# Gate columns beside the context in the readout, and an unsplit fourth chunk in the score product

**Trace summary.** How to read it: one execution, slowest core, us unless ns; L and a number is a source line. 1 busy time by engine, 2 the same in 40 slices (tenths; PEclk the granted TensorE clock), 3 DMA queues, 4 the chain that set the end, 5 groups by cost and what they waited for, 6 DMA issues and landing times.

```text
span 417.6 us, 9498 instructions
## 1 busy us (share of the span) xinstructions
PE 383.1 (92%) x2079; PEld 289.3 (69%) x2080; DVE 303.3 (73%) x1087; ACT 195.9 (47%) x453; POOL 223.9 (54%) x455
## 2 busy tenths in 40 slices
PE   1879999999999999999999999868999999999990
PEld 1656876876777777777787677546777777777760
DVE  2487888888888888888888889765785565555540
ACT  2366667667667666676676766511111111111110
POOL 8223655555565565555555665373655555555520
PEclk9999999999999999999999999988999999999996
DMA  7575687678677678678668664153445444444410
GB/s 183 148 187 145 171 220 179 173 193 210 159 202 205 156 181 225 161 184 224 163 184 221 167 179 130 48 123 77 123 138 152 151 137 134 124 139 152 144 51 0
DMA packets 31237, 65.20 MB, mean 156 GB/s; under 512 B 11306, under 2 KB 11918, under 8 KB 31216
## 3 DMA queue, kind: packets, MB, share of 16 engines
q1 hardware_dynamic: 24592, 48.38, 44.8%
q0 software_dynamic: 6624, 16.58, 12.8%
HBM read 49.62 MB, written 17.12 MB: 160 GB/s over the span
## 4 chain that ended last, share of the span: by engine, by line
PE 70%; DVE 12%; issue 6%; DMA 5%; ACT 4%; SPq 1%; POOL 1%; POOLq 0%; DVEq 0%; ACTq 0%
PE read_ps L1123 9%; PE score_ps L1162 8%; PE score_ps L1163 8%; PE score_ps L1164 8%; PE score_ps L1089 7%; PE ctx_ps L1069 6%; PE score_ps L1090 5%; PE score_ps L1091 5%; DVE ctxT_lo L956 5%; DVE st L754 4%; PE ctx_ps L1144 3%; ACT xnT_hi L677 3%; PE prob_ps L1078 3%; PE prob_ps L1101 2%; DMA ctx_sb<-mid_rows,take 2%
## 5 line engine op out<-in xcount | busy, mean ns | idle before, releaser
L1123 PE MATMUL read_ps<-ctx_sb,prT 125*112 125x512 f32 x186 | 100.4, 627 | 0.0
L956 DVE TENSOR_TENSOR ctxT_lo<-ctx_ps,ctxT_hi 128x375 fp32r<-128x375 f32 x128 | 66.3, 539 | 17.1 <-ACT ctxT_hi L638 17.0
L644 ACT ACTIVATE ctxT_hi<-ctx_ps 128x512 fp32r<-128x512 f32 x35 | 21.0, 599 | 104.1 <-PE ctx_ps L1144 104.1
L522 POOL DMA_INDIRECT token_list<-pay,pos x32 | 32.3, 1010 | 59.5 <-DVE pos L876 54.4
L1162 PE MATMUL score_ps<-w_hi,ctxT_hi 128*128 x140 | 59.7, 426 | 1.6 <-DVE ctxT_lo L895 1.6
L638 ACT ACTIVATE ctxT_hi<-ctx_ps 128x375 fp32r<-128x375 f32 x128 | 55.0, 483 | 6.1 <-PE ctx_ps L1069 5.2
L1069 PE MATMUL ctx_ps<-ident,ctx_sb 125*128 125x125 f32 x384 | 54.3, 277 | 2.7 <-DVE ctxT_lo L956 1.4
L1163 PE MATMUL score_ps<-w_hi,ctxT_lo 128*128 x140 | 56.1, 401 | 0.0
L1164 PE MATMUL score_ps<-w_lo,ctxT_hi 128*128 x140 | 56.0, 400 | 0.0
L592 POOL DMA_INDIRECT ctx_sb<-mid_rows,take x35 | 34.6, 988 | 36.6 <-DVE ctx_sb L914 33.6
L914 DVE SCALAR_TENSOR_TENSOR ctx_sb<-score_ps,li,ctx_sb 128x512 f32<-128x512 f32 x35 | 26.3, 750 | 35.3 <-PE score_ps L1165 35.3
(11 more groups left out here) (142 smaller groups left out, 771.5 us busy)
## 6 DMA issues: line engine op xcount, KB each, us to landing
ctx_sb<-in_ctx SPq DMA_DIRECT2D x32, 672.0 KB
w_raw<-in_L_ffn_W SPq DMA_DIRECT2D x32, 256.0 KB, 4.5
x_sb<-in_x SPq DMA_DIRECT2D x32, 224.0 KB, 3.1
mid_rows<-x SPq DMA_DIRECT2D x32, 224.0 KB, 2.3
ctx_sb<-in_ctx SPq DMA_DIRECT2D x32, 78.0 KB
li<-token_list SPq DMA_DIRECT2D x35, 2.0 KB, 1.7
ctx_sb<-mid_rows,take POOLq DMA_INDIRECT x35, 3.4
out_rows<-ctx_sb,put POOLq DMA_INDIRECT x35, 2.9
```

The lines of the kernel that those rows point to most:

```text
L956: dve.tensor_tensor(ctxT_lo[:, k, 0:M], ctx_ps[k % 2][:, 0:M], ctxT_hi[:, k, 0:M].bitcast(F32), ALU.subtract).then_inc(ctxT_ok, 1)
L1123: last = pe.matmul(read_out_of(j)[0:S, :], weights_of(j)[:, c, 0:S], ctx_sb[0:MP, j.slot(4), c, :], start=(c == 0), stop=(c == MC - 1))
```

**Starting point.**

| | before |
|---|---|
| median of 3 runs | 419.44 us (419.42 to 421.4) |
| the profiled execution's own time | 419.59 us |
| its span in the profile | 417.6 us |
| PE (TensorE matmul) busy | 383.1 us, 92% |
| PEld (weight load) busy | 289.3 us, 69% |
| DVE (VectorE) busy | 303.3 us, 73% |
| ACT (ScalarE) busy | 195.9 us, 47% |
| POOL (GpSimd) busy | 223.9 us, 54% |
| chain that ended last | PE 70%, DVE 12%, issue 6%, DMA 5%, ACT 4% |
| mean granted TensorE clock | 0.984 |

**Reference program.**

```python
# cross attention, xn = layernorm(x)
scores  = einsum('bsd,bmd->bsm', xn, ctx) / sqrt(D)
attn    = softmax(where(mask, scores, -1e30))
x       = x + tanh(g_xattn) * einsum('bsm,bmd->bsd', attn, ctx)   # zero where no context row is valid
# experts, xn = layernorm(x)
probs   = softmax(xn @ Wg)                                        # 8 experts
onehot  = one_hot(argmax(probs))
y       = einsum('bsh,ehd->bsed', xn, W) + b
out     = x + tanh(g_ffn) * einsum('bsed,bse->bsd', y, onehot * probs)
```

**Patch.** In the context buffer, 120 columns (SE) are put ahead of each row's 512. The turned weights are written there instead of to `prT`, so the eight gate columns lie next to the context columns. The two readout matmuls of a chunk become one of the gate columns and the first 256 context columns and one of the last 256; their results lie at both sides of a PSUM bank boundary, so that the readout is still one contiguous piece. The last batch no longer has its own place for weights and readout. In the score product, chunk `k = 3` is kept in full float32 (`xnT_full`, `ctxT_full`) and multiplied once, in place of the three fp32r matmuls; VectorE's `ctxT_lo` for that chunk goes away, and a copy of x's fourth transposed chunk is added. `ones`, `unused` and the mask's first buffers move into the end of `w_lo`.

```diff
+    HALF = D // 2
+    KS = KC - 1
...
-        ctx_sb = sb("ctx_sb", [P, 4, MC, D])
+        ctx_sb = sb("ctx_sb", [P, 4, MC, SE + D])
...
-        xnT_hi = sb("xnT_hi", [P, KC, SE], F32R)
-        xnT_lo = sb("xnT_lo", [P, KC, SE], F32R)
-        ctxT_hi = sb("ctxT_hi", [P, KC, MG], F32R)
-        ctxT_lo = sb("ctxT_lo", [P, KC, MG], F32R)
+        xnT_hi = sb("xnT_hi", [P, KS, SE], F32R)
+        xnT_lo = sb("xnT_lo", [P, KS, SE], F32R)
+        xnT_full = sb("xnT_full", [P, SE])
+        ctxT_hi = sb("ctxT_hi", [P, KS, MG], F32R)
+        ctxT_lo = sb("ctxT_lo", [P, KS, MG], F32R)
+        ctxT_full = sb("ctxT_full", [P, MG])
...
-        read_ps = ps("read_ps")
+        read_both = stack.enter_context(nc.psum_tensor("read_both", [P, 1024], F32))
+        read_a, read_b = read_both[0:S, 512 - HALF - E:512], read_both[0:S, 512:512 + HALF]
+        read_ps, pg_ps = read_both[0:S, 512 - HALF:512 + HALF], read_both[0:S, 512 - HALF - E:512 - HALF]
...
             # ScalarE, ctx_part
-                act.activation(ctxT_hi[:, k, 0:M], ctx_ps[k % 2][:, 0:M], ACT.Copy).then_inc(ctxT_hi_ok, 1)
+                if k < KS:
+                    act.activation(ctxT_hi[:, k, 0:M], ctx_ps[k % 2][:, 0:M], ACT.Copy).then_inc(ctxT_hi_ok, 1)
+                else:
+                    act.activation(ctxT_full[:, 0:M], ctx_ps[k % 2][:, 0:M], ACT.Copy).then_inc(ctxT_full_ok, 1)
...
             # ScalarE, turned_weights
-                if j.at_least(1) and weights_of(j) is prT:
-                    act.wait_ge(read_mm, j.times(1))
-                act.activation(weights_of(j)[:, :, :].rearrange("p c s -> p (c s)"), prob_ps[0:MP, 0:MC * SE], ACT.Copy
-                               ).then_inc(prT_ok, 1)
+                if j.at_least(4):
+                    act.wait_ge(read_mm, j.times(1, -3))
+                act.activation(ctx_sb[0:MP, j.slot(4), :, 0:SE],
+                               prob_ps[0:MP, 0:MC * SE].rearrange("p (c s) -> p c s", c=MC), ACT.Copy).then_inc(prT_ok, 1)
...
             # VectorE, batch
-                if soon.within(B):
-                    low_part(soon, 3)
             # VectorE, turned_x
+                dve.tensor_copy(xnT_full[:, 0:S], xT_ps[:, KS * S:KC * S]).then_inc(xnT_full_ok, 1)
...
             # TensorE, scores
-                pe.wait_ge(ctxT_ok, j.times(4, 4))
-                for k in range(KC):
+                pe.wait_ge(xnT_full_ok, j.times(1, 1))
+                pe.wait_ge(ctxT_ok, j.times(KS, KS))
+                pe.wait_ge(ctxT_full_ok, j.times(1, 1))
+                for k in range(KS):
                     pe.matmul(score_ps[a][0:SE, 0:MG], xnT_hi[:, k, :], ctxT_hi[:, k, :], start=(k == 0), stop=False)
                     pe.matmul(score_ps[a][0:SE, 0:MG], xnT_lo[:, k, :], ctxT_hi[:, k, :], start=False, stop=False)
                     pe.matmul(score_ps[a][0:SE, 0:MG], xnT_hi[:, k, :], ctxT_lo[:, k, :], start=False, stop=False)
+                pe.matmul(score_ps[a][0:SE, 0:MG], xnT_full[:, :], ctxT_full[:, :], start=False, stop=False)
...
             # TensorE, read_out
-                pe.matmul(pg_ps, weights_of(j)[:, c, 0:S], weights_of(j)[:, c, S:SE], start=(c == 0), stop=(c == MC - 1))
-                last = pe.matmul(read_out_of(j)[0:S, :], weights_of(j)[:, c, 0:S], ctx_sb[0:MP, j.slot(4), c, :],
-                                 start=(c == 0), stop=(c == MC - 1))
+                turned = ctx_sb[0:MP, j.slot(4), c, :]
+                pe.matmul(read_a, turned[:, 0:S], turned[:, S:SE + HALF], start=(c == 0), stop=(c == MC - 1))
+                last = pe.matmul(read_b, turned[:, 0:S], turned[:, SE + HALF:], start=(c == 0), stop=(c == MC - 1))
```

More of the change, by code:

```diff
@@ L153, in build @@
         ident = sb("ident", [P, P])
-        ones = sb("ones", [P, P])
         ones_bf = sb("ones_bf", [P, P], BF16)
@@ L166, in build @@
         tile_row = sb("tile_row", [1, TILES - EARLY])
-        unused = sb("unused", [P, FILL, 4])
         zeros = sb("zeros", [1, P])
@@ L172, in build @@
         w_lo = sb("w_lo", [P, E * KC * D], F32R)
+        late = w_lo[:, (B - 2) * D:B * D]
+        unused = late[:, 0:FILL * 4].bitcast(F32).rearrange("p (f c) -> p f c", c=4)
+        ones = late[:, FILL * 4:FILL * 4 + P].bitcast(F32)
+        mask_u8 = late[0:B, D:D + 128].bitcast(U8)[:, 0:M]
+        mask_add = late[0:B, D + 128:D + 384].bitcast(BF16)[:, 0:M]
         wg_sb = sb("wg_sb", [P, KC, E])
@@ L176, in build @@
         b_rows = sb("b_rows", [P, D], BF16)
-        mask_u8 = sb("mask_u8", [B, M], U8)
-        mask_add = sb("mask_add", [B, M], BF16)
         mask_row = sb("mask_row", [P, 4, M], BF16)
@@ L186, in build @@
         x_sb = sb("x_sb", [S, 4, D])
-        ctx_sb = sb("ctx_sb", [P, 4, MC, D])
+        ctx_sb = sb("ctx_sb", [P, 4, MC, SE + D])
         xn = sb("xn", [S, D])
-        xnT_hi = sb("xnT_hi", [P, KC, SE], F32R)
-        xnT_lo = sb("xnT_lo", [P, KC, SE], F32R)
-        ctxT_hi = sb("ctxT_hi", [P, KC, MG], F32R)
-        ctxT_lo = sb("ctxT_lo", [P, KC, MG], F32R)
+        xnT_hi = sb("xnT_hi", [P, KS, SE], F32R)
[4 more added lines that the diff above has]
+        ctxT_full = sb("ctxT_full", [P, MG])
         pr = sb("pr", [SE, M])
-        prT = sb("prT", [MP, MC, SE])
         x2 = sb("x2", [S, 2, D])
@@ L248, in build @@
         put = sb("put", [P, 4], U32)
-        rows, res = ctx_sb[:, 0:4, 0, :], ctx_sb[:, 0:4, 1, :]
+        rows, res = ctx_sb[:, 0:4, 0, SE:], ctx_sb[:, 0:4, 1, SE:]
         rn = w_raw
@@ L257, in build @@
         score_ps = [ps("score_ps0"), ps("score_ps1")]
-        read_ps = ps("read_ps")
+        read_both = stack.enter_context(nc.psum_tensor("read_both", [P, 1024], F32))
+        read_a, read_b = read_both[0:S, 512 - HALF - E:512], read_both[0:S, 512:512 + HALF]
+        read_ps, pg_ps = read_both[0:S, 512 - HALF:512 + HALF], read_both[0:S, 512 - HALF - E:512 - HALF]
         prob_ps = ps("prob_ps")
         xT_ps = prob_ps
-        pg_ps = ps("pg_ps")[0:S, 0:E]
         small_ps = ps("small_ps")
@@ L267, in build @@
         row_ps = ctx_ps
[L270 to L277, removed]
         y_ps = score_ps
@@ L305, in build @@
         ctxT_hi_ok, ctxT_ok = sem("ctxT_hi_ok"), sem("ctxT_ok")
-        xnT_hi_ok = sem("xnT_hi_ok")
+        xnT_hi_ok, xnT_full_ok, ctxT_full_ok = sem("xnT_hi_ok"), sem("xnT_full_ok"), sem("ctxT_full_ok")
         score_mm, max_ok, nbias_ok, pr_ok = sem("score_mm"), sem("max_ok"), sem("nbias_ok"), sem("pr_ok")
@@ L371, in load @@
                 rows_of = ctx[bass.ds(j.times(1), 1), :, :].rearrange("o (p c) d -> p (o c) d", c=MC)
-                sp.dma_start(ctx_sb[0:MAIN, j.slot(4), :, :], rows_of[0:MAIN, :, :]).then_inc(ctx_ld[j.slot(4)], 16)
-                sp.dma_start(ctx_sb[MAIN:MP, j.slot(4), :, :], rows_of[MAIN:MP, :, :]).then_inc(ctx_ld[j.slot(4)], 16)
+                sp.dma_start(ctx_sb[0:MAIN, j.slot(4), :, SE:], rows_of[0:MAIN, :, :]).then_inc(ctx_ld[j.slot(4)], 16)
+                sp.dma_start(ctx_sb[MAIN:MP, j.slot(4), :, SE:], rows_of[MAIN:MP, :, :]).then_inc(ctx_ld[j.slot(4)], 16)
             def load_mask(j):
@@ L458, in _ @@
                 pool.memset(ctxT_lo[:, :, M:ME].bitcast(F32), 0.0).then_inc(pad_ok, 1)
+                pool.memset(ctxT_full[:, M:ME], 0.0).then_inc(pad_ok, 1)
             pool.memset(mask_row[:, :, :], 0.0).then_inc(row_clear, 1)
@@ L676, in turned_x @@
                     act.wait_ge(score_mm, j.times(1))
-                act.activation(xnT_hi[:, :, 0:S], xT_ps[:, 0:KC * S].rearrange("p (k s) -> p k s", k=KC),
+                act.activation(xnT_hi[:, :, 0:S], xT_ps[:, 0:KS * S].rearrange("p (k s) -> p k s", k=KS),
                                ACT.Copy).then_inc(xnT_hi_ok, 1)
@@ L780, in center_router @@
                 dve.wait_ge(wg_ok, 1)
-                dve.tensor_copy(xnT_hi[:, :, S:SE], wg_mid[:, :, :]).then_inc(wg_ok, 1)
-                dve.tensor_copy(ctxT_hi[:, :, ME:MG], wg_mid[:, :, :]).then_inc(wg_ok, 1)
+                dve.tensor_copy(xnT_hi[:, :, S:SE], wg_mid[:, 0:KS, :]).then_inc(wg_ok, 1)
+                dve.tensor_copy(ctxT_hi[:, :, ME:MG], wg_mid[:, 0:KS, :]).then_inc(wg_ok, 1)
                 dve.wait_ge(wg_ok, 3)
-                dve.tensor_tensor(xnT_lo[:, :, S:SE], wg_mid[:, :, :], xnT_hi[:, :, S:SE].bitcast(F32), ALU.subtract
+                dve.tensor_tensor(xnT_lo[:, :, S:SE], wg_mid[:, 0:KS, :], xnT_hi[:, :, S:SE].bitcast(F32), ALU.subtract
                                   ).then_inc(wg_ok, 1)
-                dve.tensor_tensor(ctxT_lo[:, :, ME:MG], wg_mid[:, :, :], xnT_hi[:, :, S:SE].bitcast(F32), ALU.subtract
+                dve.tensor_tensor(ctxT_lo[:, :, ME:MG], wg_mid[:, 0:KS, :], xnT_hi[:, :, S:SE].bitcast(F32), ALU.subtract
                                   ).then_inc(wg_ok, 1)
+                dve.tensor_copy(xnT_full[:, S:SE], wg_mid[:, KS, :]).then_inc(wg_ok, 1)
+                dve.tensor_copy(ctxT_full[:, ME:MG], wg_mid[:, KS, :]).then_inc(wg_ok, 1)
             def split_biases():
@@ L810, in residual @@
```

(31 more changed lines are left out.)

**Predicted.** The prediction took TensorE (PE) as the limit where the change acts. Readout -7.7, scores +5.6 and handoffs -2 us summed to -4.1 us, so 415.3 us, range 410.5 to 421 us; faster 0.58, same 0.22, slower 0.20.

**Outcome.** The kernel after takes 399.06 us (398.33 to 399.68, 4 runs), the kernel before 419.69 us beside it: ratio 0.95, 95% interval 0.9468 to 0.9532, 20.6 us less. The forecast was 415.3 us with a range down to 410.5 us: the direction held, the gain was five times the forecast one (4.1 us).

The account below looks back on a forecast made before the run.

Parts of the forecast that it names:

- TensorE's sequence is the limit: Where the change acts, TensorE's matmuls follow each other with one 0.20 us gap; the change gains what leaves that sequence.
- The readout: Readout matmuls per context chunk: 1.05 us before, 520 columns at 0.945 us after; 0.08 us counted, -7.7 us over 32 x 3.
- charge for more changes of weights: Readout: each further weight change may cost something, so the 0.105 us gain a chunk was counted as 0.08 us.
- each pair pays an unhidden start: Readout, strongest opposing case: a chunk gains only 0.03 us (-2.9 us), handoff nothing, +5.6 us stays: 422.1 us; slower 0.20.
- The unsplit chunk: Scores: one unsplit 384-column matmul takes 0.70 us instead of 0.52 us for three split ones: +0.175 us a batch, +5.6 us.
- The handoff: VectorE to TensorE before the scores: one 0.54 us ctxT_lo a batch goes, smaller copy added; -2 us counted, other waits included.
- The terms as a sum: Whole kernel: readout -7.7, scores +5.6 and handoffs -2 us simply add to -4.1 us, giving 415.3 us.

**Why the prediction was too small.**

**The main cause.** The change gains 20.6 us (419.69 to 399.06 us) because TensorE's sequence of an undisturbed batch became 0.73 us shorter (7.90 to 7.17 us): three readout chunks became 0.175 us shorter each, a hidden wait of 0.31 us ahead of the scores went away, and the unsplit chunk costs 0.115 us more. The readout and the wait are worth this much only together. With the 520 columns of the readout split 512 and 8 in place of 264 and 256, all else as in the change, the kernel took 412.13 us, 13.1 us more. But with the readout changed alone it took 414.57 us, a gain of only 4.9 us, because the scores then wait longer for VectorE's last `ctxT_lo`; the unsplit chunk takes that handoff away. With the score product changed alone the gain is 6.2 us (413.35 us). So some 9.5 us come only with both.

**That TensorE's sequence is the limit and the change is worth what leaves it: right.** With the score product changed alone PE shows 40.00 us busy in a stretch of 40 us, and every term below is a distance of starts on PE.

**The readout, forecast 0.08 us a chunk, -7.7 us: mis-sized.** A chunk went from 1.05 to 0.875 us (0.44 + 0.43), 0.175 us, which times 96 is -16.8 us. The step that failed took the 0.93 us of the 512-column pair for the price of its columns (520/512 x 0.93 = 0.945 us), and then added a charge for more changes of weights. But 0.07 us of the 0.93 us were a weight load lying open behind the short gate pair: its two matmuls took 0.50 and 0.43 us, and where a 512-column pair stood behind transposes, in the readout split 512 and 8, it took 0.43 and 0.43 us. The gate's eight columns thus cost 0.12 + 0.07 = 0.19 us a chunk and not 0.12 us. At 0.86 us for the 512 columns of a pair, 520 columns cost 0.87 us, which is what the two new pairs measured. The charge for more changes of weights, and the forecast's fear that each pair pays an unhidden start, did not come: with 264 and 256 columns each matmul covers the next load.

The Trainium skill, "FP8 and Floating Point Precision", section "TensorE Precision Notes", counts four passes of the array for true float32. The Trainium skill, "TensorE: Matmul & The Clock Gate", section "Back-to-back issue gap", gives for an isolated matmul at the upper clock level its columns over 2.4 GHz plus 2.5 ns. An estimate by both, with that gap for each pass, is 4 x 264/2.4 ns + 10 ns = 0.45 us for the first pair and 0.86 us for 512 columns. The trace agrees (0.44 us, and 0.43 + 0.43 us behind transposes, at a granted clock of 1.00, the upper of the two levels).

**The unsplit chunk, forecast 0.70 us, +5.6 us: right in direction, too dear.** It takes 0.64 us against 0.525 us, +0.115 us a batch, +3.7 us. The same misreading stands behind it: that 0.93 us for 512 columns came out at four times a split matmul's price of a column was chance, since an open load was in it. A split (fp32r) matmul takes 0.175 us for 384 columns, the unsplit one 0.16 us a pass.

**The handoff, forecast -2 us: the step that missed most in proportion.** It was read from PE's idle time before the scores (0.20 us in the one batch shown, 1.5 us for `ctxT_lo` in the whole run). The wait was 0.31 us in a batch, some 10 us in all: from the last readout pair to the second score matmul the kernel before took 1.41 us where 0.93 + 0.175 were needed. That this was wait is shown: with nothing but VectorE's last subtraction moved ahead, the distance fell to 1.10 or 1.11 us in each of 29 batches. Modelled matmul ends (1.09 us for a pair after which the next can start in 0.93 us) hide a gap of up to 0.16 us, and the first weight load, which lies open after a wait, is booked as work. The idle time of the weight loads showed the wait (0.89 and 1.04 us for `ctxT_lo` in two batches). The Trainium skill, "Perfetto Trace Analysis", section "Identifying the Most-Contended Engine", calls the matmul's busy share no good measure of how close TensorE is to its peak, and names the weight loads' busy share as one to use instead. The trace agrees: the time fell by 5%, PE's busy share went from 92 to 91%, that of the loads from 69 to 76%.

**The terms as a sum: right only for the whole change.** The forecast gave the handoff a price of its own, whatever the readout takes. Alone the two parts gain 4.9 and 6.2 us, together 20.6 us. A shorter sequence on TensorE does not pull VectorE's last subtraction forward; with the readout changed alone the wait grew from 0.31 to 0.66 us a batch, and from the second readout chunk to the scores next to nothing was gained (2.62 us before, 2.61 us then).

**Order or amount of VectorE's work: partly open.** The subtraction moved ahead of the statistics it stood behind, with nothing removed, made the kernel before 5.4 us faster (414.07 us), so its place in the order cost time. But the changed readout with that exchange took 410.25 us, not below 399 us: TensorE then waited for the routing work at the end of VectorE's batch (0.48 us in the batch looked at), and of the 0.59 us a batch that the scores came earlier 0.37 us were lost ahead of the next readout. So taking the subtraction away was worth more than moving it. How much of the rest is VectorE's amount of work and how much is the pause between statistics and aggregation that the move opened was not separated: an operation added to the whole change, meant as 0.47 us, took only 0.18 us of VectorE, since it filled that pause.

**What was given back.** The terms make -16.8 + 3.7 - 10 = -23 us, the measurement -20.6 us. Most of the difference is waits that came in some batches: the mean period exceeds the shortest recurring one by 0.05 us before (7.95 against 7.90) and by 0.11 us after (7.28 against 7.17), 1.7 us more over 28 periods. A wait for the context's load shows among PE's waits after (0.4 us in one batch); that the smaller pieces of that load cause it was not tried.

**What to carry to other kernels.**

Read a handoff to TensorE from the distance between starts, and from the idle time of the weight loads, and not from the matmuls' idle time: overlapped and modelled ends hide waits of a few tenths of a microsecond that come back in every batch. Do not leave a matmul of a few columns between long ones; give its columns to a neighbour and split evenly. Before a pair's time is taken as the price of its columns, look for a row of the same shape behind other neighbours: the price of an open weight load can sit in the matmul behind the short one. When an engine's sequence becomes shorter, ask of each handoff into it whether it comes earlier too: two changes that gain little alone can be worth almost twice their sum together.

**What the runs showed of the hardware that was not expected.**

- What a short matmul costs shows partly in its neighbour. Two float32 matmuls of 8 columns took 0.12 us, and the first matmul of 512 columns behind them 0.50 us in place of 0.43 us: 0.19 us for eight columns.
- Float32 matmuls of 256, 264, 384 and 512 columns took the same 0.42 ns a column and pass where their weight loads were covered (0.43, 0.44, 0.64 and 0.86 us for four passes). Fp32r matmuls of 384 columns took 0.456 ns (0.175 us), all at a granted clock of 1.00. Why fp32r takes more was not settled.
- Three split fp32r matmuls of 384 columns (0.525 us) are only 0.115 us shorter than one float32 matmul (0.64 us), and need one subtraction on VectorE (0.54 us) more.
- An aggregation that follows its own statistics on VectorE directly starts 0.87 us after them, where another operation starts 0.60 us after: 0.27 us in which other work is nearly free. An operation of 0.54 us put in there delayed the aggregation by 0.18 us.
